# Attention and message stages of a graph network layer: moving the weight product and the roots between engines, a second bank for sums, longer lags, and one in-place ring of 8 groups

### What is the reference?

```
# layer 0, its messages
xl  = layer_norm(x)                       # per node
deg = segment_sum(1, dst);  dinv = rsqrt(deg)
agg = segment_sum((xl @ gcn_w)[src] * dinv[src] * dinv[dst], dst)
out = leaky(batch_norm(agg + xl @ rs_w + biases));  x = norm(x + out)
# layer 1, attention
h    = relu(ln(x @ W1 + b1))
w_e  = sigmoid(relu(concat(h[src], h[dst]) @ We1 + be1) @ We2 + be2)
aggr = segment_sum(w_e * h[src], dst)
gate = sigmoid(concat(h, aggr) @ Wg + bg)
x    = norm(x + ln(gate * aggr + (1 - gate) * h, g2, bt2))
```

### What does the change do?

In `make_messages` one ring `rows` of 8 groups takes the place of `x_in` and `y_out`, results are written over their inputs, a load waits until the slot's store has landed, and the store lags 6 groups instead of 3. In `attend` GpSimd keeps only the gather; the product with `g2` goes to VectorE; the root is one ScalarE `Sqrt` per batch and one VectorE reciprocal; `sum_ps` has two banks; `AHEAD` goes from 3 to 2 and most lags grow.

```diff
# make_messages
-        x_in = m.sb("x_in", [P, RING, GROUP, D])
-        y_out = m.sb("y_out", [P, RING, GROUP, D])
+        rows = m.sb("rows", [P, DEEP, GROUP, D])          # DEEP, KEPT = 8, 4
...
                 def load(s):
-                    if late(s, RING):
-                        sp.wait_ge(act_applied, s.u - RING + 1)
-                        sp.wait_ge(pool_applied, s.u - RING + 1)
-                    sp.dma_start(by_quarter(x_in[:, s.slot]), X[s.u]).then_inc(x_loaded[s.slot], 16)
+                    if late(s, DEEP):
+                        sp.wait_ge(y_stored[s.slot], s.lap * 16)
+                    sp.dma_start(by_quarter(rows[:, s.slot]), X[s.u]).then_inc(x_loaded[s.slot], 16)
...
-                over_units(sp, groups, [(0, load), (3, store)], RING)
+                over_units(sp, groups, [(0, load), (6, store)], DEEP)
...
# ScalarE and GpSimd, apply (both)
-                    if late(s, RING):
-                        act.wait_ge(y_stored[s.slot], s.lap * 16)
-                        last = act.activation(y_out[:, s.slot, t, :], x_in[:, s.slot, t, :], ACT.Identity, bias=offset[:, s.slot, t:t + 1],
-                                              scale=inverse[:, s.slot, 0, t:t + 1])
+                        last = act.activation(rows[:, s.slot, t, :], rows[:, s.slot, t, :], ACT.Identity, bias=offset[:, s.slot % KEPT, t:t + 1],
+                                              scale=inverse[:, s.slot % KEPT, 0, t:t + 1])
...
# attend
-    AHEAD = 3
+    AHEAD = 2
+        sum_ps = m.ps("sum_ps", [P, 2, UNIT])
...
# SyncE
-                    over_units(sp, units, [(1, load_rel), (2, load), (4, load_hT), (4, load_keep), (AHEAD + 13, load_x1), (AHEAD + 23, store)], RING)
+                    over_units(sp, units, [(1, load_rel), (2, load), (5, load_hT), (6, load_keep), (AHEAD + 16, load_x1), (AHEAD + 26, store)], RING)
...
# GpSimd
-                    over_units(pool, units, [(1, gather), (AHEAD + 15, scale)], RING)
+                    over_units(pool, units, [(1, gather)], RING)
...
# TensorE
-                    if late(s, 1):
-                        pe.wait_ge(changeT_ready, s.u)
-                    sum_slots(pe, sum_ps, rows[:, s.slot], weighted[:, b]).then_inc(sum_product, 1)
+                    if late(s, 2):
+                        pe.wait_ge(changeT_ready, s.u - 1)
+                    sum_slots(pe, sum_ps[:, b], rows[:, s.slot], weighted[:, b]).then_inc(sum_product, 1)
...
-                        (3, dot), (5, gates), (1, turn_edges), (7, turn_n1), (3, sum_rows), (1, pairs)]), RING)
+                        (4, dot), (7, gates), (1, turn_edges), (9, turn_n1), (5, sum_rows), (2, pairs)]), RING)
...
# ScalarE
+                def root(j):
+                    c = j.slot // BATCH
+                    act.wait_ge(widened, batch(j) + 1)
+                    if late(j, 2 * BATCH):
+                        act.wait_ge(inverted, batch(j) - 1)
+                    act.activation(guess[:, c, 0], small[:, c, 1], ACT.Sqrt).then_inc(rooted, 1)
...
-                        (3, weigh), (5, squash), (1, copy_edges), (14, lambda s: apply1(s, 0)), (7, copy_n1), (14, lambda s: apply1(s, 1)),
-                        (22, lambda s: apply2(s, 0)), (1, rectify), (22, lambda s: apply2(s, 1))]), RING)
+                        (4, weigh), (7, squash), (1, copy_edges), (16, lambda s: apply1(s, 0)), (9, copy_n1), (16, lambda s: apply1(s, 1)),
+                        (24, lambda s: apply2(s, 0)), (2, rectify), (24, lambda s: apply2(s, 1)), (11, ends_batch(root), NEXT)]), RING)
...
# VectorE
+                def scale(s):
+                    b = s.slot % 2
+                    dve.wait_ge(n1_ready, s.u + 1)
+                    if late(s, 2):
+                        dve.wait_ge(n2_ready, s.u - 1)
+                    dve.tensor_tensor(scaled[:, b], n1n[:, b], k["g2_row"][:].unsqueeze(1).to_broadcast([P, TILES, D]),
+                                       ALU.mult).then_inc(scaled_ready, 1)
...
+                def invert(j):
                     c = j.slot // BATCH
+                    dve.wait_ge(rooted, batch(j) + 1)
+                    dve.reciprocal(guess[:, c, 1], guess[:, c, 0]).then_inc(inverted, 1)
...
-                        (9, ends_batch(total), NEXT), (10, refine(3), NEXT), (4, differ), (9, ends_batch(square), NEXT), (10, refine(4), NEXT),
...
-                        (8, measure1), (10, ends_batch(shift), NEXT)]), RING)
+                        (11, ends_batch(total), NEXT), (6, differ), (11, ends_batch(square), NEXT), (0, picks),
+                        (11, ends_batch(widen), NEXT), (5, keep), (4, weigh_hot), (12, ends_batch(invert), NEXT), (8, multiply),
+                        (12, ends_batch(shift), NEXT), (8, mix), (17, scale), (18, residual), (18, measure2), (10, measure1)]), RING)
```

More of the change, by code:

```diff
@@ L636, in make_messages @@
     ON_ACT = 12
+    DEEP, KEPT = 8, 4
     PIECES = 4
@@ L650, in make_messages @@
         edges = m.ps("edges", [P, 2, 512])
-        x_loaded, y_stored = m.sems("x_loaded", RING), m.sems("y_stored", RING)
+        x_loaded, y_stored = m.sems("x_loaded", DEEP), m.sems("y_stored", DEEP)
         (ones_ready, hot_ready, edges_counted, degree_ready, measured, totalled, gapped, squared, scaled, widened, packed_ready,
@@ L670, in store @@
                     sp.wait_ge(pool_applied, s.u + 1)
-                    sp.dma_start(Y[s.u], by_quarter(y_out[:, s.slot])).then_inc(y_stored[s.slot], 16)
-                over_units(sp, groups, [(0, load), (3, store)], RING)
+                    sp.dma_start(Y[s.u], by_quarter(rows[:, s.slot])).then_inc(y_stored[s.slot], 16)
+                over_units(sp, groups, [(0, load), (6, store)], DEEP)
                 for slot, q in enumerate(y_stored):
-                    sp.wait_ge(q, len(range(slot, groups, RING)) * 16)
+                    sp.wait_ge(q, len(range(slot, groups, DEEP)) * 16)
             @block.vector
@@ L686, in run @@
                         for t in range(piece * each, (piece + 1) * each):
-                            last = dve.bn_stats(stats[:, s.slot % 2, t, :], x_in[:, s.slot, t, :])
+                            last = dve.bn_stats(stats[:, s.slot % 2, t, :], rows[:, s.slot, t, :])
                         if piece == PIECES - 1:
@@ L692, in total @@
                 def total(s):
-                    b, c = s.slot % 2, s.slot
+                    b, c = s.slot % 2, s.slot % KEPT
                     dve.wait_ge(measured, s.u + 1)
@@ L731, in pack @@
                     dve.wait_ge(widened, s.u + 1)
-                    dve.tensor_tensor(packed[:, b, 0], packed[:, b, 1], totals[:, s.slot, 1], ALU.mult).then_inc(packed_ready, 1)
+                    dve.tensor_tensor(packed[:, b, 0], packed[:, b, 1], totals[:, s.slot % KEPT, 1], ALU.mult).then_inc(packed_ready, 1)
                 def one_hot(s):
@@ L745, in invert @@
                         dve.wait_ge(pool_applied, s.u - 3)
-                    dve.reciprocal(inverse[:, s.slot], of_group(k["roots"], s)).then_inc(inverted, 1)
+                    dve.reciprocal(inverse[:, s.slot % KEPT], of_group(k["roots"], s)).then_inc(inverted, 1)
                 def shift(s):
                     dve.wait_ge(inverted, s.u + 1)
-                    dve.scalar_tensor_tensor(offset[:, s.slot], totals[:, s.slot, 0], -0.5, inverse[:, s.slot, 0],
+                    dve.scalar_tensor_tensor(offset[:, s.slot % KEPT], totals[:, s.slot % KEPT, 0], -0.5, inverse[:, s.slot % KEPT, 0],
                                              ALU.mult, ALU.mult).then_inc(shifted, 1)
-                    dve.tensor_copy(of_group(k["dinv"], s), inverse[:, s.slot, 1])
+                    dve.tensor_copy(of_group(k["dinv"], s), inverse[:, s.slot % KEPT, 1])
                 def lift(s):
                     dve.wait_ge(shifted, s.u + 1)
-                    dve.tensor_tensor(offset[:, s.slot], offset[:, s.slot], inverse[:, s.slot, 1], ALU.add).then_inc(offset_ready, 1)
+                    dve.tensor_tensor(offset[:, s.slot % KEPT], offset[:, s.slot % KEPT], inverse[:, s.slot % KEPT, 1], ALU.add).then_inc(offset_ready, 1)
                 def program(counted, first):
@@ L761, in program @@
                                              (0, measure(1)), (2, lift), (1, widen), (0, measure(2)), (1, pack),
-                                             (0, measure(3))] + first, RING)
+                                             (0, measure(3))] + first, DEEP)
                 dve.memset(ones[:], 1.0).then_inc(ones_ready, 1)
@@ L777, in apply @@
                     act.wait_ge(offset_ready, s.u + 1)
-                    if late(s, RING):
-                        act.wait_ge(y_stored[s.slot], s.lap * 16)
                     for t in range(ON_ACT):
-                        last = act.activation(y_out[:, s.slot, t, :], x_in[:, s.slot, t, :], ACT.Identity, bias=offset[:, s.slot, t:t + 1],
-                                              scale=inverse[:, s.slot, 0, t:t + 1])
```

(44 more changed lines are left out.)

### Where does the old version spend its time?

One profiled execution on the slowest core, in us unless ns is written; L12 is line 12 of the kernel. 1 busy time (PEld: TensorE's weight loads), 2 busy tenths in 40 slices (PEclk: granted clock), 3 DMA queues, 4 the chain that ended last, 5 costly groups with the idle time before them and its releaser, 6 DMA issues. The chain is left out here.

```text
span 3867.5 us, 89198 instructions
## 1 busy us (share of the span) xinstructions
PE 3141.1 (81%) x19833; PEld 2378.0 (61%) x19833; DVE 3208.9 (83%) x10124; ACT 2567.1 (66%) x5605; POOL 2448.0 (63%) x2399
## 2 busy tenths in 40 slices
PE   0011112999999995999999998999999999999993
PEld 0011111666666664888888886777777777777772
DVE  3877774777777777888888883799999999999997
ACT  0025665566665553888888885477887878878777
POOL 2014444777777773787878785566666666667662
PEclk9999999999999996999999998999999999999996
DMA  2037776777777774888888885567777777777773
GB/s 59 4 109 258 261 260 217 216 231 232 233 233 221 216 219 162 300 300 297 298 298 298 297 298 202 181 210 228 233 229 233 234 227 234 227 232 233 228 231 115
DMA packets 492578, 869.36 MB, mean 225 GB/s; under 512 B 71082, under 2 KB 99256, under 8 KB 492364
## 3 DMA queue, kind: packets, MB, share of 16 engines
q1 hardware_dynamic: 452124, 813.78, 64.5%
q0 software_dynamic: 38752, 53.67, 5.7%
q10 hardware_dynamic: 1600, 0.80, 0.1%
HBM read 584.09 MB, written 309.39 MB: 231 GB/s over the span
## 5 line engine op out<-in xcount | busy, mean ns | idle before, releaser
L1870 POOL DMA_INDIRECT att_rows<-h,att_slot_src x588 | 700.9, 1192 | 217.4 <-issue 145.8
L1110 POOL DMA_INDIRECT conv_rows<-messages,conv_slot_src x588 | 616.7, 1049 | 201.6 <-issue 174.3
L1879 POOL TENSOR_TENSOR att_scaled<-att_n1n,k_g_row 128x512 f32<-128x512 f32 x196 | 250.7, 1279 | 290.8 <-ACT att_n1n L1998 277.2
L795 POOL TENSOR_SCALAR msg_y_out<-msg_x_in,msg_inverse,msg_offset 128x128 f32<-128x128 f32 x196 | 162.6, 842 | 374.9 <-DVE msg_offset L757 374.9
L1197 ACT ACTIVATE conv_own_x<-conv_y_in,k_roots 128x128 f32<-128x128 f32 x784 | 250.3, 390 | 184.6 <-DMA conv_y_in<-messages 183.8
L1998 ACT ACTIVATE att_n1n<-att_n,att_small,att_guess 128x128 f32<-128x128 f32 x784 | 339.6, 484 | 2.5 <-DVE att_small L2173 2.5
L2011 ACT ACTIVATE att_out_sb<-att_n,att_small,att_guess 128x128 f32<-128x128 f32 x784 | 338.7, 486 | 1.2 <-DVE att_small L2173 1.1
L811 PE MATMUL msg_edges<-msg_ones,msg_hot 96*128 96x1 bf16 x588 | 46.9, 172 | 325.5 <-DVE msg_hot L738 325.5
L1473 POOL TENSOR_SCALAR emb_x_out<-emb_mixed,emb_small 128x128 f32<-128x128 f32 x392 | 222.3, 575 | 136.1 <-DVE emb_small L1437 136.1
L1482 POOL TENSOR_TENSOR emb_x_biased<-emb_x_out,k_bt_row 128x512 f32<-128x512 f32 x196 | 249.1, 1271 | 72.7 <-DVE emb_x_out L1446 71.3
L1032 DVE TENSOR_TENSOR conv_hot<-c_lane,k_slot_rel 128x384 f32<-128x384 f32 x196 | 109.4, 558 | 205.3 <-PE conv_sum_ps L212 205.3
(11 more groups left out here) (219 smaller groups left out, 10062.9 us busy)
## 6 DMA issues: line engine op xcount, KB each, us to landing
msg_x_in<-in_x SPq DMA_DIRECT2D x49, 1024.0 KB
messages<-msg_y_out SPq DMA_DIRECT2D x49, 1024.0 KB, 5.1
conv_y_in<-messages SPq DMA_DIRECT2D x196, 256.0 KB
conv_scale_in<-scale_rows SPq DMA_DIRECT2D x196, 256.0 KB, 3.7
outT<-conv_o_out SPq DMA_DIRECT2D x196, 256.0 KB, 3.9
emb_x_in<-in_x SPq DMA_DIRECT2D x196, 256.0 KB
emb_o_in<-outT SPq DMA_DIRECT2D x196, 256.0 KB, 2.9
x<-emb_x_biased SPq DMA_DIRECT2D x196, 256.0 KB
```

Of the source, the lines that this page charges most:

```text
L1110: pool.indirect_dma_start(out=rows[:, s.slot, t, :], out_offset=None, in_=y, in_offset=bass.IndirectOffsetOnAxis(ap=slot_src[:, s.slot, t: ...
L1870: pool.indirect_dma_start(out=rows[:, s.slot, c, :], out_offset=None, in_=h, in_offset=bass.IndirectOffsetOnAxis(ap=slot_src[:, at:at + 1] ...
L1879: pool.tensor_tensor(scaled[:, b], n1n[:, b], k["g2_row"][:].unsqueeze(1).to_broadcast([P, TILES, D]), ALU.mult).then_inc(scaled_ready, 1)
```

### How long did it take before?

| what | value |
|---|---|
| busy over the span | PE 81%, DVE 83%, ACT 66%, POOL 63% |
| messages stage | first row statistics at 248.5 us, last at 633.9 us |
| DVE waits for `x_in` loads in it | 102.8 us over 39 waits |
| attention, first and last `att_weight` | 2417.1 and 3794.9 us: 7.07 us a unit |
| granted TensorE clock over the span | 0.982 |
| DMA over the span | 225 GB/s |
| bytes per 1/40 of the span, slices 17 to 24 | 297 to 300 GB/s |
| POOL product `att_scaled` | 196 times, 1279 ns, 250.7 us |

### What was predicted before the run?

The prediction took TensorE and VectorE, both near full, to bound attention, and late-issued loads to bound messages. From 3854 us it took 29 for attention and 38 for messages and added 6 for the tail: 3793 us, range 3745 to 3840.

### What happened to the run time?

The kernel now needs 2.8% less time.

The kernel after takes 3748.74 us (median of four runs, 3743.65 to 3750.93) against 3853.79 us before: 105 us less, ratio 0.9722 with a 95% interval of 0.9701 to 0.9743. The forecast was 3793 us with 3745 to 3840 as its range.

What follows compares the result with a forecast made beforehand.

Steps and rivals of the forecast that it cites:

- What holds that stage: Messages: no engine is full, DMA moves 263 GB/s, and VectorE waits 29% of the time for loads allowed to start late.
- The term: Messages: with loads running ahead, the stage of 49 groups goes from 388 us to some 350, -38 us.
- at 290 GB/s, which another stage passes: Messages: the DMA rate assumed for the new stage, taken from another stage, giving some 350 us.
- eight groups in place let the loads run ahead: Messages: eight groups in place free loads from waiting until a group three or four back is applied; -38 us.
- 0.15 us a unit, 29 us: Attention: the total gain per unit and over the stage, including idle time used by the second bank and longer lags.
- The net for VectorE: Attention: small root operations and collisions go, the g2 product and a reciprocal come; about -0.13 us a unit.
- TensorE has 0.15 us to spare: Attention: assumed that TensorE doesn't need all of its 7 us a unit; the range's upper part allows for none.
- the collisions: Attention: VectorE operations slowed while GpSimd multiplies, about 12 us in 200, 0.42 us a unit, go with the GpSimd product.
- The strongest way to slower: Attention: table loads before the Sigmoid stop TensorE 2.57 us in 49 batches, 126 us, ending at 3919 us; slower overall 0.09.
- 6.3 us a unit as forecast: Attention: two table loads of 1.28 us per batch, 0.65 us a unit, lift ScalarE from 5.6 to 6.3 us of 7.
- The tail of attention: Attention's end: two more units of tail cost about 6 us.
- the sum: Whole kernel: 3854 - 29 - 38 + 6 = 3793 us.

### Why was the prediction right, and where its terms were off?

- Main cause, measured: the messages stage, whose loads of node rows are now issued further ahead, gave 97 us; attention gave 13, and the medians differ by 105. The row statistics of the messages stage ran over 385 us before and 288 us after. With only the new messages stage put into the kernel before, and 196 VectorE instructions that are never run added ahead of attention's loop (why they are needed is the last point here), it took 3771.2 us against 3882.5 us in the same runs, ratio 0.9709 (0.9669 to 0.9750), where the whole change has 0.9722. The kernel before was some 30 us slower in those runs than in others, so the stage times are the firmer evidence.
- What holds that stage was forecast rightly: no engine was full, and VectorE waited for loads that were issued too late. The term was mis-sized, 38 us forecast. The step that failed is that the stage would run "at 290 GB/s, which another stage passes": that rate was taken from another stage and was no limit of this one. The loads and stores ran at 352 GB/s, with VectorE 99.4% busy at 5.9 us a group where it had 7.9. The waiting was there to be read before: 385 us less 103 us of waiting for loads is 282 us, near the 288 measured. The next engine's busy time was the better bound than a rate seen elsewhere.
- The forecast said that eight groups in place let the loads run ahead. Eight groups alone do not. On the queue that issues both, a store that waits for its group to be applied stands ahead of later loads. With the store three groups behind again and the ring of eight kept, the statistics ended at 632.8 us, as before. With a ring of eight for loads, a second of four for results and the store six groups behind, they ended at 536.4 us, so it was not the writing in place either. The longer lag of the store, on top of the ring of eight, is what the forecast left out.
- In attention the forecast was 0.15 us a unit, 29 us; it was 12.9 us, from 7.07 to 7.00 us a unit. The net for VectorE came out near the forecast of 0.13 us: it was busy for 395.12 us of 400 at 7.07 us a unit before and for 390.76 at 7.00 after, so for 6.98 and 6.84 us a unit. With one TensorE product of 0.64 us a unit left out, attention went at VectorE's pace, 6.88 us a unit. The step that failed is the one taken without a number, that TensorE has 0.15 us to spare. It gave 0.07: after the change it is busy for 400.00 us of 400.
- That moving the product with `g2` from GpSimd to VectorE pays, as it ends the collisions, was not borne out. With the product back on GpSimd, and 48 instructions that are never run ahead of attention's loop for the same reason, TensorE's pace in the middle of attention was the same (2334 instructions in 400 us, 2331 with the product on VectorE), and a small VectorE operation that took 1272 ns before took 203 ns even so. Which of the rest (roots on ScalarE, second bank, lags) gave the 0.07 us a unit was not taken apart.
- The strongest way to slower, table loads that stop TensorE for 126 us, did not come. The loads are there, 1283 ns each, two in a batch, and ScalarE rose to 6.3 us a unit as forecast, but its waits of 0.9 us a unit for TensorE's product take them up.
- The tail of attention did not grow: 72.6 us before and 73.0 after, where 6 us more were forecast.
- So the sum was short by 59 us on the messages and had 6 us too many for the tail and 16 us too many of gain in attention. The measured 3748.74 us lies in the range, 4 us above its lower end, and that is partly luck: had attention given its 29 us beside the messages' 97, the time would have been some 16 us less, below the range.
- One way to slower was missed altogether. With only the messages stage changed, and its gain in full, the kernel took 3890.7 us against 3849.3. In its traced run, 3855.9 us, VectorE's loop in attention, moved by the longer code ahead of it, was loaded anew at most turns (172 packets of instructions instead of 69), and attention took 7.60 us a unit instead of 7.07. The kernel after escapes that by where its loop happens to lie, luck again: with 84 instructions added that are never run it took 3864.7 us, 11 us more than the kernel before in the same runs and outside the range.

### What carries over to other kernels?

Where one queue issues loads and stores in order, a store that waits for its result holds back every load behind it: put the store far enough behind in the list, and only then does a deeper ring pay. Size the gain of taking such waits away by the busy time of the next engine in that very stage, not by a rate seen in another. And when a long unrolled loop is slower for no reason in its own code, look at the packets of the instruction queue and at waits on "issue" at the loop's turn before explaining anything else; a verdict on a change that moves code should be checked with a second placement.

### What had not been expected of the hardware

- The place of a loop in an engine's program, with nothing run differently, was worth 116 us of 3749 (84 instructions in a branch not taken, beside the kernel after) and the other way took a kernel from 1.0114 to 0.9709 of the time before (196 such instructions). The signs are 169 to 172 packets of instructions against 69 to 77, and stops of VectorE, with nothing to wait for, of up to 4.6 us.
- Such stops can cost more than themselves. With the 84 instructions VectorE stopped for 104 us in all (56.4 and 47.3) and attention took 118 us longer; in the turn looked at, TensorE's granted clock fell to 0.50 after it had stood still for 3.08 us. How much of the rest is the clock was not separated. With the product on GpSimd, where VectorE has 39 us of 400 to spare, 111 us of stops (61.9 and 49.3) made attention 53 us longer.
- Which placements reload was not settled. Adding 48, 84 and 196 instructions, each to another kernel, switched it off, on, and off.
- DMA held 352 GB/s over 200 us with loads and stores of 1 MB under way together, where the same stage had 263 GB/s with its loads issued late.
